# A graph network's second edge stage: 110 groups written out, and block numbers loaded ahead of a product

**Profile.** One profiled execution on the slowest core, in us unless ns is written; L12 is line 12 of the kernel. 1 busy time (PEld: TensorE's weight loads), 2 busy tenths in 40 slices (PEclk: granted clock), 3 DMA queues, 4 the chain that ended last, 5 costly groups with the idle time before them and its releaser, 6 DMA issues. The chain is left out here.

```text
span 2133.3 us, 42934 instructions
## 1 busy us (share of the span) xinstructions
PE 1750.1 (82%) x10388; PEld 1528.9 (72%) x10389; DVE 1533.8 (72%) x2788; ACT 1076.9 (50%) x2353; POOL 1161.5 (54%) x1169
## 2 busy tenths in 40 slices
PE   3699999999999989819964868888888888766278
PEld 3499999999999979719962746666666666555267
DVE  5388888888888846534545749898989889847622
ACT  1677777777777726404421155455545455317133
POOL 0376666666666601563443467777777777512112
PEclk7799999999999989859986989999999999967579
DMA  3443333333333312233313566666666666424310
GB/s 99 130 120 108 106 107 105 107 108 104 108 108 103 100 34 80 75 129 106 117 60 124 193 187 187 194 188 190 186 191 187 190 186 183 128 64 143 116 36 28
DMA packets 132541, 267.46 MB, mean 125 GB/s; under 512 B 24029, under 2 KB 75887, under 8 KB 132406
## 3 DMA queue, kind: packets, MB, share of 16 engines
q0 software_dynamic: 63456, 191.61, 31.0%
q1 hardware_dynamic: 68534, 73.21, 11.1%
q10 hardware_dynamic: 416, 1.18, 0.2%
HBM read 225.34 MB, written 42.50 MB: 126 GB/s over the span
## 5 line engine op out<-in xcount | busy, mean ns | idle before, releaser
L318 POOL DMA_INDIRECT e_rows<-h_table,e_idx x440 | 452.5, 1028 | 216.6 <-issue 107.6
L1739 POOL DMA_INDIRECT a_rows<-kv_table,a_idx x440 | 477.0, 1084 | 137.1 <-issue 116.7
L618 PE MATMUL e_w<-w2h,e_hidl 128*128 128x256 f32 x880 | 247.9, 304 | 2.9 <-DVE e_msg L703 2.9
L588 PE MATMUL e_agg<-e_msg,e_hot 128*128 128x256 f32 x880 | 245.2, 401 | 0.0
L1821 PE MATMUL a_q<-q,a_spread 128*128 x880 | 226.4, 397 | 10.0 <-ACT a_spread L1781 6.2
L1852 PE MATMUL a_agg<-a_rows,x 128*128 128x264 f32 x880 | 229.4, 407 | 0.0
L619 PE MATMUL e_w<-w2l,e_hidh 128*128 128x256 f32 x880 | 226.8, 280 | 0.0
L703 DVE TENSOR_TENSOR e_msg<-e_w,e_rows 128x1024 f32<-128x1024 f32 x110 | 134.6, 1224 | 94.2 <-PE e_w L622 94.2
L1774 ACT ACTIVATE a_apart<-iota_n,dst_rel 128x128 f32<-128x128 f32 x440 | 141.0, 390 | 100.8 <-PE a_agg L1852 99.6
L1821 PEld LDWEIGHTS a_q<-q,a_spread 128*128 128x128 f32 x880 | 164.4, 194 | 37.3 <-issue 13.2
L1852 PEld LDWEIGHTS a_agg<-a_rows,x 128*128 128x128 f32 x880 | 170.1, 202 | 25.6
(11 more groups left out here) (456 smaller groups left out, 4205.8 us busy)
## 6 DMA issues: line engine op xcount, KB each, us to landing
e_ea<-in_eaT SPq DMA_DIRECT2D x220, 64.0 KB
m_rows<-expert_rows SPq DMA_DIRECT2D x32, 272.0 KB, 2.7
e_rows<-h_table,e_idx POOLq DMA_INDIRECT x440
a_rows<-kv_table,a_idx POOLq DMA_INDIRECT x440, 3.7
q_ab<-expert_out SPq DMA_DIRECT2D x50, 128.0 KB, 3.3
kv_table<-q_kv SPq DMA_DIRECT2D x25, 256.0 KB, 2.1
u_stage<-in_m_w SPq DMA_DIRECT2D x16, 256.0 KB
x<-in_x SPq DMA_DIRECT2D x1, 3200.0 KB, 13.4
```

The costliest lines, as they stand in the source:

```text
L318: c.nc.gpsimd.indirect_dma_start(out=rows[:, g.slot8, j, :], out_offset=None, in_=table, in_offset=bass.IndirectOffsetOnAxis(ap=idx[:, g.s ...
L588: last = mm(bank(wins[j]), hot[:, g.slot4, t, :], msg[:, g.slot4, t, :], start=False, stop=False, skip_group_check=True)
L618: mm(w, hidl[:, g.slot, cols[k]], w2h[:, k, :], start=(k == 0), stop=False)
L1739: nc.gpsimd.indirect_dma_start(out=rows[:, g.slot * IG + j, 0:2 * D], out_offset=None, in_=c.kv_dram, in_offset=bass.IndirectOffsetOnAxis( ...
```

**Old kernel.**

| | us |
|---|---|
| median of 3 runs | 2136.67 (2129.32 to 2143.99) |
| profiled execution, own time | 2135.07 |
| its span in the profile | 2133.3 |
| mean granted TensorE clock, share of full speed | 0.908 |

**Computes.**

```python
x = x + L0_gnn(layernorm(x), edge_index, edge_weight, edge_attr_64, ...)
x = x + L0_ffn(layernorm(x)[None], ...)[0]
x = x + L1_gnn(layernorm(x), src, dst, W_qkv, b_qkv, W_out, b_out)   # below
x = x + L1_ffn(layernorm(x)[None], ...)[0]

def L1_gnn(h, src, dst, W_qkv, b_qkv, W_out, b_out):
    qkv = (h @ W_qkv + b_qkv).reshape(n, 3, H, DH)        # H = 8, DH = 32
    q, k, v = (qkv[:, 0], qkv[:, 1], qkv[:, 2])
    score = einsum('ehd,ehd->eh', q[dst], k[src]) * SCALE
    mx = segment_max(score, dst, num_segments=n)
    ex = exp(score - mx[dst])
    denom = segment_sum(ex, dst, num_segments=n)
    attn = ex / denom[dst]
    h_new = segment_sum(attn[:, :, None] * v[src], dst, num_segments=n)
    h_out = transpose(h_new, (0, 2, 1)).reshape(n, DIM)
    return (h_out + h) @ W_out + b_out
```

**Change tried.** UNROLL of the stage goes from 20 to 100. With 110 groups and 4 steps ahead of them, `rounds` then has no pass left for its loop: every step is written out, with constants for group numbers and semaphore values. The block numbers are still read at run time. On TensorE, the rescaling product of place 2, with its waits, moves from ahead of the loads of the block numbers to behind them and behind the transposes of the next group's one-hot matrices.

```diff
--- before.py
+++ after.py
@@ -303,9 +303,10 @@
     end = (kind.COUNT - before) // size
     for r in range(-before, size):
         step(lambda ahead: kind(0, r + ahead))
-    with eng.Fori(1, end) as it:
-        for q in range(size):
-            step(lambda ahead: kind(it, q + ahead))
+    if end > 1:
+        with eng.Fori(1, end) as it:
+            for q in range(size):
+                step(lambda ahead: kind(it, q + ahead))
     for r in range(size * end, kind.COUNT + after + 1):
         step(lambda ahead: kind(0, r + ahead))
 
@@ -1646,7 +1647,7 @@
 class Edges:
 
 
-    COUNT, UNROLL, RING, CHUNK = NIG, 20, 10, CH // IG
+    COUNT, UNROLL, RING, CHUNK = NIG, 100, 10, CH // IG
 
     def __init__(self, it, q):
         self.n = it * self.UNROLL + q
@@ -1820,13 +1821,9 @@
                                 tr(exs, exT[:, :], c.ident[:, :]).then_inc(s_xT, 1)
                             last = mm(qp[g.pair][:, j * D:(j + 1) * D], spread[:, g.pair, j, :], window(c.q, wins[j // CT]), start=True, stop=True)
                         last.then_inc(s_q, 1)
-                    if i.place == 2 and closed(ch):
-
-                        if not real(g):
-                            pe.wait_ge(s_exp, ch + 1)
-                            tr(exs, exT[:, :], c.ident[:, :]).then_inc(s_xT, 1)
-                        need(pe, None, (s_fi, 2 * ch + 2), (s_ex, ch + 1), own=True)
-                        mm(grow, first[:, :], diag[:, :], start=True, stop=True).then_inc(s_gr, 1)
+                    if i.place == 2 and closed(ch) and not real(g):
+                        pe.wait_ge(s_exp, ch + 1)
+                        tr(exs, exT[:, :], c.ident[:, :]).then_inc(s_xT, 1)
                     m = at(-LAG)
                     if real(m):
                         moved = ahead.take(i.step, "sums", m.n) & 1
@@ -1841,6 +1838,10 @@
                         for j in range(IG):
                             last = tr(hT[:, j * P:(j + 1) * P], hot[:, h.slot * IG + j, :], c.ident[:, :])
                         last.then_inc(s_ht, 1)
+                    if i.place == 2 and closed(ch):
+
+                        need(pe, None, (s_fi, 2 * ch + 2), (s_ex, ch + 1), own=True)
+                        mm(grow, first[:, :], diag[:, :], start=True, stop=True).then_inc(s_gr, 1)
                     if real(m):
 
                         need(pe, None, (s_msg, m.n + 1), (s_acc, m.n), own=True)
```

**Effect.** About level: a run takes 0.29% less time than it did.

| | before | after |
|---|---|---|
| median of 20 runs, us | 2136.37 | 2129.53 |
| lowest to highest, us | 2128.09 to 2143.99 | 2120.89 to 2136.19 |
| ratio, 95% interval | 1 | 0.9971 (0.9958 to 0.9983) |
| span of the profiled execution, us | 2133.3 | 2134.3 |
| edge stage: first key product to the last of 110, us | 611.0 | 605.7 |

The kernel became 0.29% faster, 6.2 us (3.6 to 9.0), where 13.7 us were forecast. The profiled execution of after is one of its slower ones: its first gather was issued 7.6 us later, behind code that the change doesn't touch. So the stages are compared, and the totals by the medians.

A forecast was written before the change was run, and what follows sets the result against it. The prediction took VectorE to set the pace of the second layer's edge stage. It summed 2136.67 - 13 (loop boundaries) - 1 (moved product) = 2123 us, with 2108 to 2138 as the range.

The forecast's parts named there:

- VectorE sets the pace of the stage: Second layer's edge stage: VectorE's operations follow each other but for gaps of 0.15 to 0.26 us, 21.65 us per chunk.
- Four boundaries at 3.1 to 3.85 us, 12 to 15 us: Edge stage's old loop: one entry and three jumps back idle VectorE on the path; removing them saves 12 to 15 us.
- Straight code adds no cost per step: Written-out steps: straight code ahead of and behind the loop shows the same chunk, so no new cost per step.
- The moved product is worth 0 to 2 us: TensorE's rescaling product behind the transposes: comes at about 1522.3 us, still in time for VectorE; gain 0 to 2 us.
- its rival: Loads not hidden, VectorE waits 0.6 us in 27 chunks (16 us), written-out code stalls: 2153 us; slower by over 1%: 0.07.
- Slower if the written-out code stalls for instructions: Part of the slower case, 2153 us: written-out steps stall for instructions as often as the loop; slower by over 1%: 0.07.

**Why the prediction was right in direction and wrong in size.**

The main cause of the measured outcome: writing the steps out takes about 15 us of loop boundaries off VectorE, but GpSimd needs about 610 us to issue the stage's gathers (609.9 to 612.9 us in the three kernels with all gathers in which it waited for next to nothing), and the stage was 611.0 us long. It could shrink only to 605.7 us, and the kernel became 6.2 us faster (ratio 0.9971, 0.9958 to 0.9983).

**"VectorE sets the pace of the stage", read from one chunk without gaps: true of that chunk, wrong as the ground for the sum. This is the step that failed.** VectorE did set the pace of an undisturbed chunk of four groups, 21.65 us, of which it was busy 20.2 and idle 1.4 in gaps of its own chain. But over the stage GpSimd issued 440 gathers in 612.0 us before and 609.9 after. The page before had it in one line, 477.0 us busy and 137.1 us idle before the gathers: 614 us together, the whole stage. The idle part was taken for slack because "issue" ended it. It is a fixed 0.30 us in front of each gather. VectorE's boundary stalls had let GpSimd run ahead, from 3.2 us at the first group up to 14.0 at group 90 and 6.9 at the last. After the change the last group stands at 3.8 us, and eleven key products wait for a gather where two did. Those 3.1 us and the 2.2 us by which GpSimd itself got faster are the 5.3 us that the stage gained. With a quarter of the gathers left out (thinned, below) the writing-out alone took the kernel to 0.993 of before (0.9911 to 0.9948), while the kernel before with the same gathers left out stayed at 1.0002 (0.9982 to 1.0022): about 15 us by the boundaries alone, 6 us by both parts with all gathers.

**"Four boundaries at 3.1 to 3.85 us, 12 to 15 us": the right size for the boundaries.** The 15 us with the gathers thinned is that number, in part by luck: the four aren't alike. Chunk by chunk, the loop against the written-out code, both with the gathers thinned, the entry cost 1.3 us and the three jumps back 5.2, 3.7 and 4.0, which makes 14.1. The term failed as a term of the sum, because it lay on the path only as far as GpSimd left room: by the two traces that is 5.3 us of the stage.

**"Straight code adds no cost per step": right.** Written out and with gathers thinned, a chunk takes 21.63 us; in the loop it took 21.66.

**"The moved product is worth 0 to 2 us": wrong in sign where it could be measured alone.** It does cut TensorE's idle time ahead of the transposes from 1.12 us to about 0.4 to 0.5, and VectorE indeed hadn't waited for that. But with the loop kept, the rescaling product comes 2.34 us after the transpose of the exponentials instead of 1.20, VectorE waits for it in most chunks, some 0.25 us, and the kernel is slower (1.0034, 1.0017 to 1.005). With the steps written out the total times don't show it: 0.9971 with it and 0.998 (0.9963 to 0.9997) without; 0.9925 (0.9897 to 0.9953) and 0.993 with the gathers thinned. The traces show a small cost there too: chunks of 21.76 us instead of 21.63, and with the gathers thinned a stage of 596.4 us instead of 591.3, each from one execution. The forecast had this as its rival, VectorE waiting 0.6 us in each chunk; a chunk of the loop became 0.35 to 0.7 us longer. Why the product comes later in the loop than in the written-out code, when the order is the same, wasn't tried.

**"Slower if the written-out code stalls for instructions": didn't happen.** The 21.63 us of a chunk leave no room for it.

What stays open is how the 6.2 us divide between the two parts with all gathers in place. The intervals of 0.9971 and 0.998 overlap. It is also open how far the 610 us of GpSimd are its own: some 60 of them are gathers held up while VectorE multiplies (below), and with the product moved in the kept loop, where VectorE ran otherwise against GpSimd, the holds came to 49 us.

**What to carry to other kernels.**

Before a stall on the busiest engine is priced, add up busy time and per-instruction gaps for each other engine over the whole stage, and compare the sum with the stage's length. An engine that queues transfers back to back can be the limit at 78% "busy". A stall that comes off the path is worth at most what the next engine has run ahead by the end, and what that engine itself can still gain; the trace before shows the first. To test such a cap, take work away from the suspected engine in both kernels: here that changed the kernel before by nothing and the changed one by about 10 us. It also took away most falls of TensorE's clock, so a test of this kind needs a second figure beside it; here it is the suspected engine's own row of gathers without a wait.

**What the runs showed of the hardware.**

**A gather that starts while VectorE multiplies two tensors of SBUF is held until that product has ended.** In the kernel before, the 99 gathers that started inside the value product (both inputs in SBUF) took 1.56 us in the mean, up to 1.95; the 63 that started inside the key product (one input in PSUM) took 0.95, and so did the 107 inside the reduction and the 36 inside the sums' addition. A held gather ends 0.82 us after the product's end (median of both kernels). Timeline of the kernel before:

```profile
1514.98 1.22 DVE L1895 TENSOR_TENSOR a_rows<-a_rows 128x1024 f32<-128x1024 f32 x1
1515.14 1.88 POOL L1739 DMA_INDIRECT a_rows<-kv_table,a_idx  x1 [0.30 <-issue]
```

The product ends at 1516.20, the gather at 1517.02. Over the stage this is some 60 us in both kernels (all durations above 0.95 us, summed): 440 times 1.25 us and 60 us are the 610 us. That the holds are caused by the product is read from this coincidence; a kernel without it wasn't run. The Trainium skill, "SBUF — State Buffer", "SBUF: two separate sides", says that VectorE and GpSimd share one pair of ports as an exclusive lock, which a VectorE operation with two SBUF inputs takes against a GpSimd operation that reads SBUF. The trace agrees for this product, with 1.56 us against 0.95. It doesn't for a scan: 25 gathers of the kernel before started in the first 0.1 us of VectorE's scan of two SBUF tensors (0.5 us long) and took 0.95 us all the same, ending 0.49 us behind it.

**A jump back in the loop cost 3 us on several engines at once.** At the jump at 1461 us VectorE stood 3.08 us and ScalarE 2.60 us with nothing to release them:

```profile
1461.92 0.19 ACT L1768 COPY a_idx<-src_i 128x4 int32 x1 [2.60 <-issue]
...
1464.23 0.70 DVE L1889 TENSOR_TENSOR sums<-sums,a_agg 128x528 f32 x1 [3.08 <-issue]
```

The Trainium skill, "Runtime: NRT & Kernel Launch", "Instruction fetch mechanics", says that a taken branch to a target outside the pages held stalls the engine until the page is fetched, and that straight code is streamed ahead. The 3 us of idle time at each of the three jumps back, the smaller cost of the loop's entry (a chunk 1.3 us longer, where the jumps' were 3.7 to 5.2) and the 21.63 us chunks of the written-out code agree with that; no run here separates the fetch from other costs of the branch.
